# Second attention: the order of the placing transfers, and which engine exchanges height and width of the queries' low halves

**Profiler page.** One profiled execution on the slowest core, in us unless ns is written; L12 is line 12 of the kernel. 1 busy time (PEld: TensorE's weight loads), 2 busy tenths in 40 slices (PEclk: granted clock), 3 DMA queues, 4 the chain that ended last, 5 costly groups with the idle time before them and its releaser, 6 DMA issues.

```text
span 994.0 us, 13064 instructions
## 1 busy us (share of the span) xinstructions
PE 888.3 (89%) x5390; PEld 341.6 (34%) x5390; DVE 640.7 (64%) x973; ACT 476.9 (48%) x484; POOL 504.7 (51%) x191
## 2 busy tenths in 40 slices
PE   3999987999999997888848999999996989999988
PEld 2335531333333224334623333333233432222223
DVE  4987789666666266556449766666336587777723
ACT  2386552455555541424600555555643526666560
POOL 0011001489899970000310688988940518988890
PEclk9999996899999998876979999999997979999999
DMA  7023613110000004001771000000020000000001
GB/s 222 1 64 66 95 32 88 43 44 12 12 2 12 12 1 138 1 0 30 141 129 51 1 1 12 12 13 1 12 72 24 1 1 1 13 13 10 7 10 63
DMA packets 25043, 36.33 MB, mean 37 GB/s; under 512 B 7628, under 2 KB 14604, under 8 KB 24984
## 3 DMA queue, kind: packets, MB, share of 16 engines
q1 hardware_dynamic: 22424, 29.21, 11.6%
q0 software_dynamic: 2560, 6.30, 3.5%
HBM read 14.80 MB, written 1.57 MB: 16 GB/s over the span
## 4 chain that ended last, share of the span: by engine, by line
PE 68%; DVE 18%; ACT 5%; POOL 4%; issue 2%; DMA 2%; SPq 1%; DVEq 0%; POOLq 0%; ACTq 0%
PE banks L646 68%; DVE negmax_half L1690 6%; DVE negmax_half L1714 4%; POOL probs L588 4%; DVE probs L1654 3%; DMA ka<-stage 1%; DVE xn_o L1579 1%; DVE stats L1852 1%; SPq L427 1%; DVE values L1574 1%; ACT ka L1423 1%; ACT probs L1312 1%; DMA x<-in_x 1%; DVE x L1858 0%; ACT wproj L1282 0%
## 5 line engine op out<-in xcount | busy, mean ns | idle before, releaser
L1714 DVE TENSOR_REDUCE negmax_half<-banks 128x1 f32<-128x512 f32 x384 | 252.4, 688 | 115.7 <-PE banks L646 115.0
L588 POOL TENSOR_TENSOR probs<-probs,arena 128x2048 f32<-128x2048 f32 x52 | 236.0, 4539 | 113.0 <-ACT arena L1473 68.5
L646 PE MATMUL banks<-ka,qa 96*128 96x512 f16 x384 | 155.2, 408 | 19.5 <-DMA ka<-stage 11.4
L1690 DVE TENSOR_REDUCE negmax_half<-banks 128x1 f32<-128x512 f32 x192 | 119.5, 682 | 51.6 <-PE banks L646 51.4
L646 PE MATMUL banks<-qa,ka 97*128 97x512 f16 x384 | 148.5, 387 | 1.2 <-ACT probs L1473 1.2
L646 PE MATMUL banks<-qb,kb 128*128 128x512 f16 x384 | 147.4, 384 | 0.0
L1473 ACT ACTIVATE arena<-banks 128x1024 f32<-128x1024 f32 x100 | 101.7, 1024 | 77.8 <-PE banks L646 73.2
L588 POOL TENSOR_TENSOR probs<-probs,stage 128x2048 f32<-128x2048 f32 x26 | 118.4, 4556 | 11.3 <-ACT stage L1473 8.1
L646 PE MATMUL banks<-xn_o,arena 128*128 128x512 f16 x378 | 92.9, 405 | 14.7 <-DVE xn_o L1579 13.9
L646 PE MATMUL banks<-kb 32*128 32x512 f16 x768 | 85.2, 390 | 15.3 <-DVE negmax_half L1690 11.0
L646 PEld LDWEIGHTS banks<-qa,ka 97*128 97x128 f16 x384 | 37.7, 98 | 104.7 <-ACT arena L1473 31.0
(11 more groups left out here) (229 smaller groups left out, 1229.4 us busy)
## 6 DMA issues: line engine op xcount, KB each, us to landing
probs<-in_wqkv SPq DMA_DIRECT2D x6, 576.0 KB, 5.6
qa<-rinv SPq DMA_DIRECT2D x9, 256.0 KB
qa<-in_wqkv SPq DMA_DIRECT2D x3, 576.0 KB, 8.1
wproj<-in_wproj SPq DMA_DIRECT2D x3, 576.0 KB, 4.1
ka<-in_onehot SPq DMA_DIRECT2D x12, 130.0 KB
x<-in_x SPq DMA_DIRECT2D x3, 512.0 KB, 4.4
kb<-in_onehot SPq DMA_DIRECT2D x12, 128.0 KB
qb<-kb POOLq DMA_DIRECT2D x8, 192.0 KB, 8.0
```

Of the source, the lines that this page charges most:

```text
L588: nc.gpsimd.tensor_tensor(prob(l, b, 0), prob(l, b, 0), prob(l, b, t), ALU.add)\
L646: return nc.tensor.matmul(o, lhs, rhs, start=start, stop=stop, skip_group_check=True)
L1690: nc.vector.tensor_reduce(negmax_half[:, j * QT + tq, h:h + 1], banks[:, GH + j if b == 0 else 6 + n % 2, :], AX.X, ALU.max, negate=True). ...
L1714: nc.vector.tensor_reduce(negmax_half[:, n // 2, n % 2:n % 2 + 1], banks[:, bank_of_maximum(l, b, n), :], AX.X, ALU.max, negate=True).then ...
```

**Starting point.**

| | before |
|---|---|
| median of 3 runs | 994.51 us |
| the profiled execution | 995.83 us |
| its span | 994.0 us |
| PE busy | 888.3 us (89%) |
| DVE busy | 640.7 us (64%) |
| ACT busy | 476.9 us (48%) |
| POOL busy | 504.7 us (51%) |
| granted clock of TensorE, mean | 0.938 |

**Reference program.**

```python
def _L2_conv_ref(x, qkv_w, qkv_b, proj_w, proj_b, rel_pos_h, rel_pos_w, num_heads):
    b, h, w, c = x.shape
    ...
    qkv = (x.reshape(b, hw, c) @ qkv_w.T + qkv_b).reshape(b, hw, 3, nh, hd)
    qkv = jnp.transpose(qkv, (2, 0, 3, 1, 4)).reshape(3, b * nh, hw, hd)
    q, k, v = (qkv[0], qkv[1], qkv[2])
    attn = jnp.einsum('bqd,bkd->bqk', q * scale, k)
    rh = rel_pos_h[_rel_pos_idx(h, h)]
    rw = rel_pos_w[_rel_pos_idx(w, w)]
    r_q = q.reshape(b * nh, h, w, hd)
    rel_h = jnp.einsum('bhwc,hkc->bhwk', r_q, rh)
    rel_w = jnp.einsum('bhwc,wkc->bhwk', r_q, rw)
    attn = attn.reshape(b * nh, h, w, h, w) + rel_h[:, :, :, :, None] + rel_w[:, :, :, None, :]
    attn = jax.nn.softmax(attn.reshape(b * nh, hw, hw), axis=-1)
    out = jnp.einsum('bqk,bkd->bqd', attn, v)
...
x = x + _L1_conv_ref(_gn(x), ...)
x = x + _L2_conv_ref(_gn(x), ...)
```

**Change tried.** SyncE places first the queries' high halves in qa alone, then the high relative parts, then key group 0 in ka and kb, and after it the queries' high halves in qb and key groups 1 and 2. GpSimd makes the turned low halves in ScalarE's place, then places the first low relative part and the low half of key group 0 in kb; it waits for the high half of key group 0 to land in ka and then places the second low relative part, the queries' low halves in qb and the low halves of key groups 1 and 2. The waits are split to match, with four new semaphores for the transfers and one for the copies. In the layer of the experts VectorE makes the low halves of the experts' weights after the normalised input instead of before it, and TensorE waits for each of them where it is used.

```diff
@@ -425,6 +426,12 @@
                     own = half_of(l, t, g, n, a)[HD * j:HD * j + HD, :]
                     to = dst[HD * r:HD * r + HD, g, j, :]
                     queue.dma_start(to, own).then_inc(L[l][("placed", "low_placed")[a] + str(n % 2)], 16)
+
+        def place_one(queue, dst, r, t, g, n, a, done):
+
+            for j in range(GH):
+                queue.dma_start(dst[HD * r:HD * r + HD, g, j, :], half_of(2, t, g, n, a)[HD * j:HD * j + HD, :])\
+                    .then_inc(L[2][done], 16)
 
         def place_rel(queue, l, kind, a):
 
...
@@ -547,10 +554,18 @@
             load_rel(2, 1)
             load_vbias(2, 0)
             sp.wait_ge(L[0]["x_done"], CH * NHALF)
-            for n, (t, g) in enumerate(PLAIN_UNITS[2]):
-                if n == CH:
-                    place_rel_high(2)
-                place_high(2, t, g, n)
+            for g in range(CH):
+                sp.wait_ge(L[2]["hi"], g + 1)
+                place_one(sp, qa, 0, 0, g, g, 0, "q_placed")
+            place_rel_high(2)
+            for g in range(CH):
+                n = CH + g
+                sp.wait_ge(L[2]["hi"], n + 1)
+                place_one(sp, ka, 0, 1, g, n, 0, "first_keys" if g == 0 else f"placed{n % 2}")
+                place_one(sp, kb, 1, 1, g, n, 0, f"placed{n % 2}")
+                if g == 0:
+                    for h in range(CH):
+                        place_one(sp, qb, 0, 0, h, h, 0, "q_rest")
             load_proj(2, 1)
             sp.wait_ge(L[2]["prep_read"], PREP_TILES[2])
             load_vbias(3, 1)
...
@@ -626,10 +636,25 @@
                     pool.wait_ge(L[0]["taps_read"], taps_read_count(len(POOL_UNITS)))
                 place_low(0, t, g, n)
             attention(0)
-            for n, (t, g) in enumerate(PLAIN_UNITS[2]):
-                if n == CH:
-                    place_rel_low(2)
-                place_low(2, t, g, n)
+            for g in range(CH):
+                pool.wait_ge(L[2]["lo"], g + 1)
+                nc.gpsimd.tensor_copy(turned[2][1][:, g, :].rearrange("p (w h) -> p w h", h=SIDE),
+                                      q16[2][1][:, g, :].rearrange("p (h w) -> p w h", w=SIDE))\
+                    .then_inc(low_turned, 1)
+            pool.wait_ge(L[2]["prep_read"], REL_AT[2] + SIDE // 4)
+            place_rel(pool, 2, KINDS[2][0], 1)
+            pool.wait_ge(L[2]["lo"], CH + 1)
+            place_one(pool, kb, 0, 1, 0, CH, 1, f"low_placed{CH % 2}")
+            pool.wait_ge(L[2]["first_keys"], 16 * GH)
+            pool.wait_ge(L[2]["rel_low_placed"], 16 * GH)
+            pool.wait_ge(L[2]["prep_read"], REL_AT[2] + REL_TILES)
+            place_rel(pool, 2, KINDS[2][1], 1)
+            for g in range(CH):
+                place_one(pool, qb, 1, 0, g, g, 1, "q_low_placed")
+            for g in range(1, CH):
+                n = CH + g
+                pool.wait_ge(L[2]["lo"], n + 1)
+                place_one(pool, kb, 0, 1, g, n, 1, f"low_placed{n % 2}")
             attention(2)
             for u in range(2 * CH):
                 pool.wait_ge(L[3]["hi"], u + 1)
...
@@ -817,8 +842,8 @@
                     tiles = tiles[a:a + 1] if a < CH - 1 else tiles[a:]
                     if 0 in tiles:
 
-                        pe.wait_ge(lay["placed0"], 16 * PLACES)
-                        pe.wait_ge(lay["placed1"], 16 * PLACES * 2)
+                        pe.wait_ge(lay["q_placed"], 16 * GH * CH)
+                        pe.wait_ge(lay["first_keys"], 16 * GH)
                         pe.wait_ge(lay["rel_placed"], 16 * 2 * GH)
                     for m in tiles:
                         max_tile(l, 0, m)
...
@@ -870,7 +895,8 @@
                 for m in range(REL_TILES):
                     n = REL_AT[l] + m
                     if kind_and_index(l, m) == (0, 0):
-                        pe.wait_ge(turned_ready, 4 * CH)
+                        pe.wait_ge(turned_ready, 3 * CH)
+                        pe.wait_ge(low_turned, CH)
                     pe.wait_ge(lay["prep_read"], max(n - 5, NHALF * CH))
                     relative_tile(l, m, n % 6)
 
...
@@ -879,8 +905,10 @@
             def attention(l):
                 lay = L[l]
                 if l:
-                    for i in range(2):
-                        pe.wait_ge(lay[f"placed{i}"], 16 * PLACES * CH)
+                    pe.wait_ge(lay["q_rest"], 16 * GH * CH)
+                    pe.wait_ge(lay["q_low_placed"], 16 * GH * CH)
+                    pe.wait_ge(lay["placed0"], 16 * PLACES)
+                    pe.wait_ge(lay["placed1"], 16 * (PLACES + GH))
                 pe.wait_ge(lay["rel_placed"], 16 * 2 * GH)
                 if l == 0:
                     pe.wait_ge(lay["scaled"], len(POOL_UNITS))
...
@@ -952,7 +980,7 @@
                     max_tile(l, 1, n)
                 if l:
                     for i in range(2):
-                        pe.wait_ge(lay[f"low_placed{i}"], 16 * LOW_PLACES * CH)
+                        pe.wait_ge(lay[f"low_placed{i}"], 16 * LOW_PLACES * (1 + i))
                 pe.wait_ge(lay["rel_low_placed"], 16 * 2 * GH)
                 for b in range(BLOCKS):
                     for t in range(KT):
...
@@ -1159,7 +1187,7 @@
 
             def experts():
                 lay = L[1]
-                pe.wait_ge(lay["fc_lo"], FC_PARTS - 1)
+                pe.wait_ge(lay["fc_lo"], 1)
                 for c in range(NHALF):
                     pe.wait_ge(xn_lo, CH * NHALF + CH * (c + 1))
                     for a in range(CH):
...
@@ -1179,6 +1207,7 @@
                                       a + i + j == 0, a + i == CH)
                     last.then_inc(lay["fc1_full"], 1)
 
+                pe.wait_ge(lay["fc_lo"], 2)
                 first_layer(0)
                 pe.wait_ge(lay["logt"], 1)
                 for k in range(KT):
...
@@ -1205,6 +1234,8 @@
                             .then_inc(lay["weight_full"], 1)
                         n += 1
                 pe.wait_ge(lay["gelu"], CH * NHALF)
+                pe.wait_ge(lay["fc_hi"], FC_PARTS)
+                pe.wait_ge(lay["fc_lo"], FC_PARTS - 1)
                 for c in range(NHALF):
                     for o in range(CH):
                         at = banks[:, 2 + c * CH + o, :]
...
@@ -1374,16 +1405,14 @@
                     table(l)
                 for n, (t, g) in enumerate(PLAIN_UNITS[l]):
                     if l == 2 and n == CH:
-                        turn_low(2, CH - 1)
                         relative(l)
                     act.wait_ge(lay["prep_read"], UNIT_AT[l][n] + NHALF)
-                    if n >= 2:
-                        act.wait_ge(lay[f"placed{n % 2}"], 16 * PLACES * (n // 2))
+                    if n == CH + 2:
+                        act.wait_ge(lay["first_keys"], 16 * GH)
+                        act.wait_ge(lay[f"placed{n % 2}"], 16 * GH)
                     nc.scalar.activation(half_of(l, t, g, n, 0), kfull[g % 2], ACT.Copy).then_inc(lay["hi"], 1)
                     if l == 2 and n < CH:
                         turn(turned[2][0][:, g, :], kfull[g % 2])
-                        if n >= 1:
-                            turn_low(2, n - 1)
 
             def third_qkv():
 
...
@@ -1555,8 +1584,6 @@
                     weights_low(l, W_ORDER[l][0])
                 elif l == 1:
                     fc_low(0, router16[:, 1, :, :], router, router16[:, 0, :, :])
-                    fc_low(1, fc1_16[:, 1, :, :], fc1, fc1_16[:, 0, :, :])
-                    fc_low(2, bias_lo, fc2b, bias_hi)
                 dve.wait_ge(norm_step["mean"], l + 1)
                 link(nc.vector.tensor_copy(gn_small[:, 0, :], banks[:, 6, 0:CH]))
                 link(nc.vector.tensor_tensor(gn_small[:, 3, :], moments[:, :, 0], gn_small[:, 0, :], ALU.subtract))
...
@@ -1565,8 +1592,6 @@
                     .then_inc(norm_step["spread"], 1)
                 if l != 1:
                     weights_low(l, W_ORDER[l][1 if l else 0])
-                else:
-                    fc_low(3, fc2_16[:, 1, :, :], fc2, fc2_16[:, 0, :, :])
                 dve.wait_ge(norm_step["std"], l + 1)
                 link(nc.vector.reciprocal(gn_small[:, 3, :], gn_small[:, 2, :]))
                 for c in range(NHALF):
...
@@ -1580,6 +1605,10 @@
                                                 ALU.subtract).then_inc(xn_lo, 1)
                 if l >= 2:
                     weights_low(l, W_ORDER[l][2])
+                elif l == 1:
+                    fc_low(1, fc1_16[:, 1, :, :], fc1, fc1_16[:, 0, :, :])
+                    fc_low(2, bias_lo, fc2b, bias_hi)
+                    fc_low(3, fc2_16[:, 1, :, :], fc2, fc2_16[:, 0, :, :])
 
             def fc_low(n, dst, src, high):
 
...
@@ -1730,8 +1759,8 @@
 
                 def low(u):
                     t, g = units[u]
-                    if u >= 2:
-                        dve.wait_ge(lay[f"low_placed{u % 2}"], 16 * LOW_PLACES * (u // 2))
+                    if u == CH + 2:
+                        dve.wait_ge(lay[f"low_placed{u % 2}"], 16 * GH)
```

(7 more changed lines are left out.)

**Estimate beforehand.** The prediction took transfers ahead of the second attention's first key as the bound. Its terms, 9.8 (transfers) + 0.8 (copies) + 0.4 (clock) = 11 us, took 994.5 to 983.5 us, range 980.5 to 987.5.

**After the run.** New time over old: 0.9885, so faster.

The kernel takes 983.08 us (median of 4 runs, 980.62 to 983.55) against 994.50 us before (4 runs); the ratio is 0.9885, 95% interval 0.9865 to 0.9905, or 11.4 us less. The profiled execution took 983.55 us, its span is 981.8 us.

A forecast was written before the change was run, and what follows sets the result against it.

The forecast's parts named there:

- The transfers bound the stretch: Second attention's preparation: TensorE idles 11.40 us behind full DMA engines; about 1,960 KB leave the first key's path, 9.5 to 10 us.
- the landing of the key: Second attention: first key group, issued near 498 us, lands after 4 to 5 us; first maximum at 502 to 503, not 512.3.
- The relative part begins 0.8 us sooner: Second attention's relative tiles: GpSimd's copies replace ScalarE's 1.90 us ones, the third unit's halves come about 0.8 us sooner, passed on.
- TensorE starts the maxima at a better clock: Second attention's maxima: without the idle stretch TensorE doesn't start at clock 0.62; 0.5 us at most, counted as 0.4 us.
- The postponed transfers end before the scores: Second attention: some 3.8 MB postponed take 20 to 25 us from 502 on, ending before the scores at about 533.
- The moved low halves in the layer of the experts bring 0: Layer 1: the moved low halves were not on the path and count 0.

**Why the prediction held, and where its terms were off.**

983.5 us was forecast and 983.08 us measured. The main cause is the order of the transfers: the first maximum of the second attention needs the queries in qa, the high relative parts and one key group in ka, and before the change that key stood behind transfers which nobody needed yet. With the new order 1.64 MB less pass between the first key projection and the first maximum (2,116 KB in place of 3,755 KB, worked out from time and rate of both stretches), and TensorE's wait for the key fell from 11.40 to 3.17 us. The new order alone, with ScalarE's copies kept, took 987.5 us with a wait of 3.76 us. The new kernel with one of the postponed placements (0.77 MB) put back ahead of the key took 987.96 us, with a wait of 8.50 us. The old order with a wait for ka alone took 994.02 us against 995.02 us before (ratio 0.9969 to 1.0007, so no gain clear of noise), with a wait of 8.97 us: the narrower wait is the small part, 2.4 us of that wait. The second gain is in the relative tiles ahead of the keys, which TensorE now makes at the full clock: from the norm to the first key projection it is 2.87 us less, where 0.8 us were forecast.

Point by point:

- *The transfers bound the stretch; about 1.96 MB leave the path; worth 9.5 to 10 us.* The mechanism was right, the size somewhat high: 1.64 MB left, and the stretch from the first key projection to the first maximum shrank by 8.22 us. The term that was off is the landing of the key: it was taken to land 4 to 5 us after its issue, and its last transfer took 5.77 us.
- *The relative part begins 0.8 us sooner, and that is all that GpSimd's copies in ScalarE's place bring.* The 0.83 us are there. Missed were 2.04 us: the relative part itself fell from 14.00 to 11.96 us. TensorE's idle stretch ahead of it shrank from 4.08 to 3.24 us, and the clock then granted was 1.00 instead of 0.72, so that the first eight tiles took 4.24 us. The step that failed is that a gain of 0.8 us in a wait was counted as 0.8 us, without a look at the clock behind the wait. With ScalarE's high half of the third query group held back in the new kernel, and nothing else changed, the idle stretch was 4.55 us, the clock 0.75, the eight tiles took 5.84 us and the relative part 13.55 us. So 1.6 of the 2.04 us go with the clock; the other 0.4 us are there at the lower clock too once ScalarE is free. The gain needs both parts of the change: with the copies alone on GpSimd ScalarE still waited 1.59 us for placements of qb, with the order alone it was still copying, and TensorE was idle for 3.97 and 4.00 us, with relative parts of 13.56 and 14.06 us. Copies alone took 991.03 us.
- *TensorE starts the maxima at a better clock, 0.4 us.* The stretch of the first block's maxima is 1.25 us shorter (28.97 to 27.72 us). The reason was half right: the first maximum still started at the lower clock (0.59 us, as before the change), but the first one at the full clock (0.38 us) came 3.75 us behind it in place of 5.71 us.
- *The postponed transfers end before the scores.* Right: the DMA share is 1.06 until 520 us and 0.39 in the ten microseconds after it; the scores begin at 531.64 us and wait for none.
- *The moved low halves in the layer of the experts bring 0.* Right: from the second norm's first step to the third's it is 58.09 us before and 58.15 us after.
- *Not in the sum: 1.5 us are given back from the end of those maxima on.* Most of it is clock again. From the first score on 13 matmuls run at 1.2 GHz where 7 did, and with starts 0.43 us apart at that clock and 0.22 us at the other, 6 x 0.21 = 1.3 us. Timeline before, then after:

```profile
545.77 0.63 PE L646 MATMUL banks<-qa,ka 97*128 97x512 f16 x1
546.20 0.63 PE L646 MATMUL banks<-qb,kb 128*128 128x512 f16 x1
...
548.33 0.58 PE L646 MATMUL banks<-qa,ka 97*128 97x512 f16 x1
548.75 0.38 PE L646 MATMUL banks<-qb,kb 128*128 128x512 f16 x1
```

```profile
531.64 0.63 PE L671 MATMUL banks<-qa,ka 97*128 97x512 f16 x1
532.07 0.63 PE L671 MATMUL banks<-qb,kb 128*128 128x512 f16 x1
...
536.76 0.57 PE L671 MATMUL banks<-qa,ka 97*128 97x512 f16 x1
537.16 0.38 PE L671 MATMUL banks<-qb,kb 128*128 128x512 f16 x1
```

So that the total is right to 0.4 us is in part luck, as errors cancel: 2.0 us too little for the relative part and 0.9 us for the maxima, against 1.6 us too much for the key and 1.5 us given back. The two profiled spans, which differ by 12.2 us where the medians differ by 11.4 us, also differ by 1.4 us ahead of the second attention, though the layer of the experts, the only changed part there, takes as long as before (58.09 and 58.15 us); that is the size of what such a comparison can't tell.

The Trainium skill, page "DMA: Bandwidth & Descriptors", section "Issuing engines are not separate DMA queues", says that transfers issued by the scalar, sync or GpSimd engine end up on the same 16 DMA engines and interleave. The trace agrees: the placement put back was issued by GpSimd, the key by SyncE, and the key's wait grew by 5.3 us.

**What to carry to other kernels.**

When an engine waits for a transfer while the DMA engines are full, list what the first consumer really reads and let everything else be issued behind it, on every issuing engine, since a transfer of GpSimd's delays one of SyncE's (0.77 MB cost 5.3 us here). Check that what is postponed ends before its own consumer, by the share of the DMA engines in that stretch. And price an idle stretch of TensorE with the clock behind it: 1.3 us more of idle time (4.55 in place of 3.24 us) brought the next work 2.9 us later here.

**What the runs showed that was not expected.**

TensorE's clock decides more than the length of a wait says. In seven traces the idle stretch before the relative part was 3.24 us twice, and the first eight tiles then took 4.24 us; it was 3.97 to 4.55 us in the other five, and where the tiles ran without a wait between them they took 5.84 us (with the copies moved alone, and with the third high half held back). The Trainium skill, page "TensorE: Matmul & The Clock Gate", section "What's actually happening", has it that the clock is half by default and "activity releases the throttle". The traces agree: the clock behind 3.97, 4.08 and 4.55 us is 0.72, 0.72 and 0.75, means of time at 1.2 and then at 2.4 GHz.

The length of the idle stretch alone doesn't decide it, though. The wait for the first key in the kernel after is 3.17 us, shorter than the 3.24 us that cost nothing, and the maxima behind it start at the lower clock:

```profile
499.84 0.59 PE L671 MATMUL banks<-ka,qa 96*128 96x512 f16 x1 [3.17 <-DMA ka<-stage]
...
501.50 0.63 PE L671 MATMUL banks<-ka,qa 96*128 96x512 f16 x1
...
503.59 0.38 PE L671 MATMUL banks<-ka,qa 96*128 96x512 f16 x1
```

With the third high half held back the wait for the key was 3.27 us, and the second maximum again took 0.63 us. So these traces give no length of idle time that is safe; what else decides was not tested.

GpSimd's exchange of height and width of 128x1024 float16 took 1.90 to 1.96 us, ScalarE's 1.86 to 1.90 us: for this copy the two engines are nearly equally fast.

What stays open is why the clock came back later after the first scores in the kernel after (13 slow matmuls against 7). The stretches just ahead of the first score, before and then after:

```profile
540.00:541.89 1.89, 0.29 (x16) 0.30 (x16) 1.34 (x3) 0.00 (x0) 0.00 (x0) 1.00 0.38 99
541.90:545.77 3.87, 3.32 (x16) 0.65 (x7) 2.93 (x5) 0.60 (x1) 0.00 (x0) 0.50 0.01 3
```

```profile
527.90:530.30 2.40, 1.62 (x20) 0.56 (x20) 1.60 (x3) 0.60 (x1) 0.00 (x0) 1.00 0.12 42
530.32:531.64 1.32, 1.11 (x4) 0.31 (x3) 1.21 (x3) 0.00 (x0) 0.00 (x0) 0.50 0.00 1
```

Before, the clock had been low for 3.9 us when the scores began, after the change for 1.3 us, so that more of the slow time fell on the scores. With the new order and ScalarE's copies kept it was the same as after (clock 0.55 in the first 6 us of scores), in the kernel before and in the runs with a wait of over 8 us for the key it was not (0.75 to 0.79); nothing was run to tell it apart.
